# Loading each adjacency tile in four column blocks instead of one transfer

## The edit

A load of one adjacency tile becomes four transfers on the same queue, each of 2,048 columns (8 KB) of all 128 rows. The four raise the same semaphore, and the sign pass waits for four times the count.

```diff
+        ADJ_PARTS = 4
...
             def adj_load(i):
                 if i.at_least(2):
                     sp.wait_ge(sign_done, i.n - 1)
-                sp.dma_start(adj_sb[:, i.slot(2), :], adj[bass.ds(i.n * P, P), :])\
-                  .then_inc(adj_in[i.slot(2)], 16)
+                for part in range(ADJ_PARTS):
+                    mine = slice(part * (T // ADJ_PARTS), (part + 1) * (T // ADJ_PARTS))
+                    sp.dma_start(adj_sb[:, i.slot(2), mine], adj[bass.ds(i.n * P, P), mine])\
+                      .then_inc(adj_in[i.slot(2)], 16)
...
             def sign(i):
-                act.wait_ge(adj_in[i.slot(2)], 16 * (i.round(2) + 1))
+                act.wait_ge(adj_in[i.slot(2)], 16 * ADJ_PARTS * (i.round(2) + 1))
```

## The computation

```python
Ab = A > 0
keep = Ab & (jnp.cumsum(Ab.astype(jnp.int32), axis=1) <= 64)
cnt = keep.sum(axis=1, keepdims=True).astype(X.dtype)
nb_mean = (keep.astype(X.dtype) @ X) / jnp.maximum(cnt, 1.0)
xj = leaky_relu(nb_mean @ W_nb.T + b_nb)
xi = leaky_relu(X @ W_line.T + b_line)
x = x + xi + where(cnt > 0, xj, 0)      # X is layernorm(x)
# then: layernorm, top 8 of 64 experts with 512 slots each, and a shared expert
```

## Baseline

| what | value |
|---|---|
| device time, median of 3 | 2496.46 us (2492.22 to 2498.61) |
| profiled execution, time / span | 2493.96 us / 2492.3 us |
| busy share of the span: TensorE, VectorE, ScalarE, GpSimd | 84%, 72%, 60%, 54% |
| adjacency loads issued, first and last | 34.3 us and 1192.5 us |
| VectorE busy from 70 to 1240 us | 949.15 of 1170 us |
| ScalarE idle until an adjacency load landed | 4.2 us, 2 times |
| HBM traffic | 510.74 MB read, 63.06 MB written |

### Profiler output for the unedited kernel

How to read it: one execution, slowest core, us unless ns; L and a number is a source line. 1 busy time by engine, 2 the same in 40 slices (tenths; PEclk the granted TensorE clock), 3 DMA queues, 4 the chain that set the end, 5 groups by cost and what they waited for, 6 DMA issues and landing times.

```text
span 2492.3 us, 39058 instructions
## 1 busy us (share of the span) xinstructions
PE 2082.3 (84%) x11841; PEld 1687.0 (68%) x11841; DVE 1794.3 (72%) x3458; ACT 1506.7 (60%) x1989; POOL 1349.5 (54%) x1195
## 2 busy tenths in 40 slices
PE   0388838887489378888869999999999999999997
PEld 0266536654366265666648888888888888888886
DVE  5589958889498767989846666676666766666663
ACT  5677638775488367788625555555555555555553
POOL 0355545554455345555524666666655656566664
PEclk9999969999699689999979999999999999999998
DMA  8978838876478458788435666666665666666663
GB/s 347 362 302 325 313 110 316 313 298 261 157 287 323 164 206 323 290 321 318 157 102 151 152 161 150 160 151 158 155 158 145 150 156 155 140 162 152 161 152 34
DMA packets 211901, 523.22 MB, mean 210 GB/s; under 512 B 53159, under 2 KB 154984, under 8 KB 201437
## 3 DMA queue, kind: packets, MB, share of 16 engines
q1 hardware_dynamic: 134412, 428.08, 45.9%
q0 software_dynamic: 77184, 92.56, 20.6%
q10 hardware_dynamic: 80, 0.02, 0.0%
HBM read 510.74 MB, written 63.06 MB: 230 GB/s over the span
## 4 chain that ended last, share of the span: by engine, by line
PE 59%; DMA 12%; DVE 12%; issue 9%; POOL 4%; ACT 3%; DVEq 0%; POOLq 0%; SPq 0%; ACTq 0%
PE bank L1297 15%; PE bank L1299 14%; PE bank L1298 14%; DMA near<-xn_d,idx 10%; DVE idx L890 7%; PE bank L1243 5%; POOL near L520 3%; PE bank L1253 2%; PE bank L1332 2%; PE bank L1225 2%; ACT sign_sb L649 2%; PE bank L1265 1%; DVE idx_more L919 1%; DVE sign_sb L912 1%; DMA near<-xn_d,idx_more 1%
## 5 line engine op out<-in xcount | busy, mean ns | idle before, releaser
L520 POOL DMA_INDIRECT near<-xn_d,idx x512 | 527.0, 1029 | 542.6 <-issue 250.2
L890 DVE FIND_INDEX8 idx<-ones,sign_sb 128x8 uint32<-128x8200 bf16 x64 | 556.4, 8693 | 0.0
L649 ACT ACTIVATE sign_sb<-adj_sb,minus_half 128x8192 bf16<-128x8192 int32 x64 | 455.3, 7115 | 95.0 <-DVEq L939 90.8
L594 POOL DMA_INDIRECT gathered<-rows_d,slot_ids x256 | 294.9, 1152 | 384.8 <-DVE slot_ids L1092 244.1
L614 POOL DMA_INDIRECT out<-y_sb,add_ids x256 | 434.4, 1697 | 107.4 <-issue 86.0
L730 ACT ACTIVATE silu<-bank 128x512 f32<-128x512 f32 x256 | 151.8, 593 | 455.9 <-PE bank L1299 455.9
L1243 PE MATMUL bank<-mean_diag,near 128*128 128x128 f32 x2048 | 274.9, 291 | 172.7 <-POOLq L564 125.9
L1297 PE MATMUL bank<-slots_high,w_high 128*128 128x512 f32 x1024 | 407.1, 398 | 13.9 <-issue 10.7
L1299 PE MATMUL bank<-slots_high,w_low 128*128 128x512 f32 x1024 | 400.7, 391 | 0.0
L1298 PE MATMUL bank<-slots_low,w_high 128*128 128x512 f32 x1024 | 400.5, 391 | 0.0
L1243 PEld LDWEIGHTS bank<-mean_diag,near 128*128 128x128 f32 x2048 | 256.7, 201 | 186.2 <-POOLq L564 86.0
(11 more groups left out here) (141 smaller groups left out, 3397.1 us busy)
## 6 DMA issues: line engine op xcount, KB each, us to landing
adj_sb<-in_adj SPq DMA_DIRECT2D x64, 4096.0 KB, 13.4
w_sb<-in_w SPq DMA_DIRECT2D x192, 512.0 KB, 4.2
rows_d<-row SPq DMA_DIRECT2D x64, 160.0 KB
sign_sb<-in_x SPq DMA_DIRECT2D x8, 1024.0 KB, 8.2
xn_d<-adj_sb SPq DMA_DIRECT2D x8, 1024.0 KB, 8.0
x_sb<-in_x SPq DMA_DIRECT2D x64, 128.0 KB
xn_sb<-xn_d SPq DMA_DIRECT2D x64, 128.0 KB
near<-xn_d,idx POOLq DMA_INDIRECT x512, 9.2
```

The source lines that it names most:

```text
L520: pool.indirect_dma_start(out=out_ap, out_offset=None, in_=xn_d, in_offset=bass.IndirectOffsetOnAxis(idx_ap, 0), bounds_check=T - 1, oob_i ...
L594: pool.indirect_dma_start(out=gathered[s][:, q, :], out_offset=None, in_=rows_d, in_offset=bass.IndirectOffsetOnAxis(slot_ids[t.slot(4)][: ...
L649: act.activation(sign_sb[:, i.slot(2), 0:T], adj_sb[:, i.slot(2), :], ACT.Sign, bias=minus_half[:, :], scale=1.0, accum_out=sign_sum[:, i. ...
L890: dve.max_index(idx[s][:, :], ones8[:, :], sign_sb[:, s, :]).then_inc(idx_ready, 1)
```

## Measured

New time over old: 0.9901, so faster.

The kernel became faster: 2470.37 us (median of 4 runs, 2466.72 to 2471.77) against 2495.69 us (2492.22 to 2498.61), a ratio of 0.9901 with a 95% interval of 0.9879 to 0.9924. That is 25 us off, inside the range and short of the 34 us that the sum had.

A forecast was written before the change was run, and what follows sets the result against it. The prediction took a two-tile loop, with gathers held behind 32 KB adjacency rows, as the bound. About 34 of TensorE's 39.3 us of waits would go: 2496.5 - 34 is about 2462 us, range 2405 to 2502.

The forecast's parts named there:

- the range: The whole kernel's predicted time: 2405 to 2502 us around 2462 us.
- the sum: Graph stage: about 34 of TensorE's 39.3 us of waiting for gather landings goes, so 2496.5 - 34 is about 2462 us.
- The mechanism: Adjacency-reading stage: 1 KB gather packets wait their turn behind 32 KB load rows in the same 16 DMA engines.
- the loop over two tiles: Sets the adjacency stage's pace: VectorE's search, eight gathers, their landing, TensorE's sum, second shared product, VectorE's next work and search.
- landings of about 5 us: Graph-stage gathers: landing expected at about 5 us, estimated between their 9.2 us and the expert stage's 3.2 us.
- the forecast's path: Adjacency stage: from search through gathers and TensorE to VectorE, with TensorE waiting 39.3 us for landings and VectorE then for TensorE.
- the next bound: VectorE, busy 949 of 1,170 us in the adjacency stage, would set the pace once the landing waits go.
- the load had slack: Adjacency load: may land a few us later than its 13.4 us, inside about 10 us of slack.
- The 192 further issues on SyncE: Cost of the extra adjacency transfers: about 0.35 us each on SyncE, claimed to be off the path.
- The slower end: Shorter pieces move slower or SyncE's issue delays other loads; sign pass waits about 0.5 us per tile: 2528 us; slower 0.11.

## Review

### Why the prediction was right, and where its sum was wrong

**The mechanism was right: long packets of the load held up the gathers.** The forecast was that gathers of 1 KB rows wait behind the adjacency load's 32 KB rows in the shared DMA engines, and that TensorE and the loop over two tiles wait for them. Rows loaded in pieces of 8 KB made 35,041 packets of 8 KB and more out of 10,464, the gathers' median landing fell from 9.2 to 6.2 us, and the kernel from 2495.69 to 2470.37 us. One transfer per tile with pieces of 8 KB took 2475.44 us; four transfers per tile with whole rows of 32 KB took 2494.45 us. So the length of the packets is the cause, not the number of transfers. It is not the whole of a gather's delay: with only the first 256 columns of nearly every tile loaded, a gather landed in 2.5 us.

**The gathers are where most of it is paid.** Between the first and the last search of the graph stage the change took off 24.2 us (1152.2 to 1128.0). With the first eight gathers of every tile left out, 8 KB pieces took off only 5.5 us there (1098.1 to 1092.6), and 9.4 us of the kernel's median (2440.36 to 2430.95) where they took 25.3. So some 16 to 19 us go away with the gathers; a caution is that without them another cost could hide behind another wait.

The Trainium skill's page "DMA: Bandwidth & Descriptors" (section "Queues, rings and completion order") says that each DMA engine goes round the queues that have work, and takes a whole packet, typically of 9 to 17 descriptors, from one before it turns to the next. The trace agrees from 32 to 8 KB: gathers and load are on different queues, and the landing fell when only the packets became shorter. From 8 to 2 KB it went only from 6.2 to 6.1 us. That a packet of the page is one that the trace counts, one for each piece of a row, is not shown.

**The term that was mis-sized is the share of TensorE's waiting that goes away.** I took landings of about 5 us and said that 34 of the 39.3 us of waits would go. Landings came to 6.2 us and the waits to 23.9 us: 15.4 us went. One fault is the landing. The estimate lay between two landings of the trace before, but the lower one, 3.2 us, came from the expert stage. With hardly any adjacency load a gather of the graph stage lands in 2.5 us, and with pieces of 2 KB still in 6.1 us and a time of 2477.09 us. So there is a part that shorter packets do not remove, and I had counted most of it as removed. What makes that part (queued bytes, or the rate of the engines) these runs do not tell. The other fault is the step from landing to wait. The landing fell by 3.0 us, nearly as much as the longest wait before (3.1 us), and still 42 waits of up to 1.4 us are left. With 2 KB pieces landings of 6.1 us went with 30.0 us of waits, and with one transfer in 8 KB pieces landings of 6.4 us with 23.5 us. Why so much waiting stays is open.

**Terms were missing, and they made up for some of that.** From the first search to the last VectorE is busy 936.5 us before and 936.1 after, so the 24.2 us came off its waits. Its largest wait there, for TensorE's second shared product, was 87.5 us before; the next three before, and then the same four after the change (who waited <- for whom: us in total, times, longest):

```profile
DVE e_top L987 <- ACT e_sb L662: 50.8, 45, 4.9
DVE count L881 <- issue: 32.1, 4, 8.8
DVE idx L890 <- PE bank L1243: 9.2, 2, 9.0
```

```profile
DVE base L1041 <- PE bank L1256: 77.3, 28, 19.6
DVE e_top L990 <- ACT e_sb L665: 45.9, 44, 4.9
DVE count L884 <- issue: 26.1, 4, 7.2
...
DVE idx L893 <- PE bank L1246: 6.6, 1, 6.6
```

The waits for TensorE, where the forecast's path ends, fall from 96.7 us (87.5 and 9.2) to 83.9 (77.3 and 6.6), by 12.8 us. Another 10.9 us come from rows that the sum did not count on: waits for ScalarE fell by 4.9 us, and waits with no releaser by 6.0. So it is partly luck that 34 us forecast and 25 measured lie as near as they do. VectorE, which the forecast took for the next bound, still waits 83.9 us for TensorE after the change.

The waits with no releaser stand at four turns of the loop over tiles, before the count of the next tile. They were 32.1 us before and 26.1 after, 29.5 (32 KB) and 24.8 (8 KB) without the gathers, and 11.7 with hardly any load. Packet length alone does not order them: four transfers of whole rows had 28.8 us, pieces of 2 KB 28.3. A code load is a likely cause: the Trainium skill's "Runtime: NRT & Kernel Launch" (section "Instruction fetch mechanics") says that a taken branch to code outside the window held by the engine has to wait for a DMA fetch. The DMA view of each of the four stretches before (the first is 499.9 to 507.4 us) has three packets on a queue of instructions that moved 137 in the whole run:

```profile
q14 instruction: 3, 0.02, 0.8%
```

So code came in during these waits; that VectorE waited for it is not shown.

**That the load had slack was right.** The forecast let the load land a few us later at no cost, within about 10 us of slack. ScalarE's waits for a landing of the load stayed at 2 times, 4.2 us before and 4.4 us after. The 192 further issues on SyncE showed nowhere on the path, and four whole-row transfers, with as many issues, cost no time either. The 10 us came from no row, and the size of the slack was not measured.

**The slower end did not come at 8 KB.** The worry was that shorter pieces move at a lower rate. The queue's share of the engines rose from 45.9% to 46.5% with 8 KB pieces, and to 50.8% with 2 KB, where the gain stopped growing.

**Why the gain is far below the chain's share.** From 70 to 1240 us, landings of these gathers made 21.4% of the chain before and 10.2% after, which is 250 and 119 us of 1170. Some 131 us left that row, but the end moved by 25 us: other rows took their place, as the view by line shows. Before and after:

```profile
by line: DMA near<-xn_d,idx 21.4%; issue 16.5%; DVE idx L890 15.4%; PE bank L1243 11.2%; POOL near L520 6.1%; PE bank L1253 4.6%; ACT sign_sb L649 3.5%; PE bank L1225 2.9%; PE bank L1265 2.5%; DVE idx_more L919 2.3%; DVE sign_sb L912 2.2%; 
```

```profile
by line: issue 20.4%; DVE idx L893 13.9%; DMA near<-xn_d,idx 10.2%; PE bank L1246 9.6%; POOL near L523 9.0%; PE bank L1256 5.1%; PE bank L1228 4.8%; ACT sign_sb L652 4.1%; PE bank L1268 3.6%; DVE idx_more L922 2.3%; DVE sign_sb L915 2.2%; D
```

The gathers' own issue on GpSimd (L520, then L523) goes from 6.1% to 9.0%, TensorE's products L1225 and L1253 (then L1228 and L1256) rise too. The total of the waiter (39.3 us) was the better bound of the prize than the length of the transfer on the chain.

### What to carry to other kernels

Where small gathers on the path run beside a bulk load that has slack, look at the packet sizes of the load: pieces of 8 KB instead of 32 KB cost the load next to nothing here and took a third off the gathers' landing. Cut the pieces, not only the transfer: four transfers of whole rows gained nothing, and going on to 2 KB gained nothing more. To size such a gain, take the waits of the engine that waits and a landing measured with the same traffic about, not the transfer's share of the chain and not a landing from another stage.

### What the runs showed that was not expected

- With hardly any adjacency load a gather lands in 2.5 us, with a load in 2 KB pieces in 6.1 us, in 8 KB pieces in 6.2 us and in 32 KB pieces in 9.2 us: more than half of the delay by the bulk load was not a matter of its packet length.
- Waits at the turns of a loop, with no releaser in the trace, changed with the load beside them: 32.1 us in 4 times before, 26.1 with pieces of 8 KB, 28.3 with pieces of 2 KB, 11.7 with hardly any load.
